# Second attention: one piece for the diagonal blocks of four heads in the scan, and one stage for the norm and the projections ahead of it

**Profiler page.** The page is one execution under the profiler, slowest core; times in us unless marked ns, Lnnn a source line. Parts: engine busy times, 40 slices in busy tenths (PEclk is TensorE's granted clock), DMA queues, the critical chain, the costliest instruction groups (busy, mean ns, idle before and its releaser), DMA issues. The chain is left out here.

```text
span 1791.9 us, 42720 instructions
## 1 busy us (share of the span) xinstructions
PE 1619.5 (90%) x14612; PEld 1011.7 (56%) x14612; DVE 1362.8 (76%) x2792; ACT 1090.8 (61%) x2092; POOL 690.1 (39%) x804
## 2 busy tenths in 40 slices
PE   3899999999999999999965848899999999986997
PEld 1577777877777877777852524333333333323555
DVE  3477877877877878878768657989898988836774
ACT  4566666666666666666645642266666666665553
POOL 1655555555545545545504126021212121224012
PEclk9899999999999999999996969899999999987999
DMA  4322111221211221211100030100000000000001
GB/s 138 93 52 49 47 41 45 49 50 45 49 41 44 50 50 44 50 41 44 41 1 1 1 109 9 19 13 16 14 15 16 14 17 12 10 1 1 1 13 36
DMA packets 53108, 61.85 MB, mean 35 GB/s; under 512 B 11345, under 2 KB 32018, under 8 KB 53010
## 3 DMA queue, kind: packets, MB, share of 16 engines
q1 hardware_dynamic: 53010, 60.55, 13.8%
HBM read 18.57 MB, written 2.10 MB: 12 GB/s over the span
## 5 line engine op out<-in xcount | busy, mean ns | idle before, releaser
L1705 ACT ACTIVATE a_prob<-psum 128x1024 f32<-128x1024 f32 (+3 forms) x384 | 290.8, 813 | 181.9 <-PE psum L1669 181.8
L1745 DVE TENSOR_REDUCE a_mx<-psum 128x1 f32<-128x512 f32 (+3 forms) x608 | 366.3, 655 | 35.7 <-PE psum L1651 23.4
L1737 POOL TENSOR_SCALAR_AFFINE_SELECT a_prob<-a_prob 128x256 f32<-128x256 f32 x256 | 102.5, 406 | 380.3 <-ACT a_prob L1705 377.6
L1648 PE MATMUL psum<-a_kd,a_qp 128*128 128x512 f16 (+3 forms) x768 | 226.3, 339 | 20.0 <-DVE a_mx L1745 6.4
L446 POOL TENSOR_TENSOR a_swp<-a_swp,a_sin 128x512 f32<-128x512 f32 x128 | 163.2, 1275 | 161.0 <-DMA a_swp<-a_lin 161.0
L802 DVE TENSOR_REDUCE a_nmax<-psum 128x1 f32<-128x1024 f32 (+7 forms) x256 | 191.0, 747 | 1.0 <-PE psum L517 1.0
L674 ACT ACTIVATE a_prob_big<-psum,a_nmax 128x1024 f32<-128x1024 f32 (+3 forms) x128 | 121.9, 952 | 103.2 <-DVE a_nmax L802 101.4
L1648 PEld LDWEIGHTS psum<-a_kd,a_qp 128*128 128x128 f16 x768 | 70.9, 98 | 194.2 <-DVE a_mx L1745 130.7
L1690 PE MATMUL psum<-a_prob,a_vg 128*32 128x512 f32 (+3 forms) x1536 | 164.5, 500 | 6.6 <-POOL a_prob L1737 5.9
L450 POOL TENSOR_TENSOR a_rope<-a_swp,a_cosd 128x512 f32<-128x512 f32 x128 | 164.0, 1281 | 12.5 <-POOL a_swp L446 4.8
L797 DVE TENSOR_TENSOR a_pt_lo_big<-psum,a_pt_hi_big 128x512 f16<-128x512 f32 (+3 forms) x256 | 138.4, 581 | 30.2 <-ACT a_pt_hi_big L669 30.2
(11 more groups left out here) (278 smaller groups left out, 4381.1 us busy)
## 6 DMA issues: line engine op xcount, KB each, us to landing
a_swp<-a_lin SPq DMA_DIRECT2D x256, 128.0 KB, 2.3
a_qp<-a_q_part SPq DMA_DIRECT2D x192, 16.0 KB
a_kd<-a_k_part SPq DMA_DIRECT2D x192, 16.0 KB
x<-_attn_hidden_states_dram SPq DMA_DIRECT2D x4, 512.0 KB, 5.7
a_w_raw<-in_L_attn_Wq_dram SPq DMA_DIRECT2D x16, 128.0 KB, 2.2
a_w_raw<-in_L_attn_Wk_dram SPq DMA_DIRECT2D x16, 128.0 KB, 2.3
a_w_raw<-in_L_attn_Wv_dram SPq DMA_DIRECT2D x16, 128.0 KB, 2.3
a_wo_raw<-in_L_attn_Wo_dram SPq DMA_DIRECT2D x1, 2048.0 KB
```

What stands on the lines that cost most here:

```text
L1648: last = pe.matmul(to[:, j * n:(j + 1) * n], qp[:, w % 3, t * P:(t + 1) * P], kd[:, w % 3, j0 + j, a:e], start=True, stop=not edge)
L1705: act.activation(prob_at(u, i)[:, 2 * pair:2 * pair + 2, a % BANK:a % BANK + e - a], c.psum[:, pair_of(u, i):pair_of(u, i) + 2, 0:e - a], ...
L1745: dve.tensor_reduce(mx[:, t, j0:j0 + per, a // BANK], work(("S", w, i))[:, 0:per * (e - a)].rearrange("p (j n) -> p j n", j=per), AX.X, AL ...
```

**Old kernel.**

| What | Value |
| --- | --- |
| median of three runs | 1792.9 us |
| profiled execution: its own time, its span | 1793.79 us, 1791.9 us |
| TensorE busy, share of the span | 1619.5 us, 90% |
| VectorE busy | 1362.8 us, 76% |
| ScalarE busy | 1090.8 us, 61% |
| GpSimd busy | 690.1 us, 39% |

**Computes.**

```python
x = L0_attn_hidden_states                      # (2, 1024, 256)
x = x + _layernorm(_L0_attn_ref(_layernorm(x), ...))   # 16 heads of 128, rope, causal
x = x + _layernorm(_L0_ffn_ref(_layernorm(x), ...))    # 256 -> 704 -> 256, ternary weights
x = x + _layernorm(_L1_attn_ref(_layernorm(x), wq, wk, wv, wo))
x = x + _layernorm(_L1_ffn_ref(_layernorm(x), ...))    # 256 -> 1024 -> 256

def _L1_attn_ref(x, wq, wk, wv, wo):           # 32 query heads of 8, 8 key/value heads
    q = (x @ wq).reshape(b, s, 32, 8).transpose(0, 2, 1, 3)
    k = (x @ wk).reshape(b, s, 8, 8).transpose(0, 2, 1, 3)
    v = (x @ wv).reshape(b, s, 8, 8).transpose(0, 2, 1, 3)
    q, k = _apply_rope(q, cos, sin), _apply_rope(k, cos, sin)
    k, v = jnp.repeat(k, 4, axis=1), jnp.repeat(v, 4, axis=1)
    scores = jnp.einsum('bhqd,bhkd->bhqk', q, k) / 8 ** 0.5
    scores = jnp.where(causal[None, None], scores, -jnp.inf)
    probs = jax.nn.softmax(scores, axis=-1)
    out = jnp.einsum('bhqk,bhkd->bhqd', probs, v)
    return out.transpose(0, 2, 1, 3).reshape(b, s, 256) @ wo
```

**Change tried.** Three things are edited. The constants' block no longer ends on the landing of x: each of the four loads has a semaphore of its own, and the first norm's statistics wait for them one by one. norm_and_turn and the projections of the second attention become one block: the norm, the transposes (now into two banks in turn), the weight splitting and the projections are interleaved by hand, v is made last, loops are unrolled, and the row of -1 in kd is written by four DMAs from a line that GpSimd fills, where VectorE added a column to kd. In the scan, the diagonal block of a query tile is cut off from the rest of its row of scores for all four heads and is one piece of 4 x 128 columns, whose mask product covers 512 columns and comes ahead of the four score products; the maxima of a tile come from up to three columns.

```diff
-    x_loaded, filled, selected = c.sem("x_loaded"), c.sem("filled"), c.sem("selected")
+    x_loaded = [c.sem(f"x_loaded{q}") for q in range(4)]
+    filled, selected = c.sem("filled"), c.sem("selected")
     with nc.Block() as block:
         @block.sync
         def _(sp):
             xv = x_in.rearrange("b (t p) d -> p (b t) d", p=P)
             for q in range(4):
-                sp.dma_start(c.x[:, 4 * q:4 * q + 4, :], xv[:, 4 * q:4 * q + 4, :]).then_inc(x_loaded, 16)
-            sp.wait_ge(x_loaded, 64)
+                sp.dma_start(c.x[:, 4 * q:4 * q + 4, :], xv[:, 4 * q:4 * q + 4, :]).then_inc(x_loaded[q], 16)
...
-                norm.statistics(dve, c.x, 0, FIRST)
+                def statistics(q):
+                    dve.wait_ge(x_loaded[q], 16)
+                    norm.statistics(dve, c.x, 4 * q, 4 * q + 4)
+
+                statistics(0)
                 norm.variance(dve, 0)
-                norm.statistics(dve, c.x, FIRST, 2 * FIRST)
+                statistics(1)
                 norm.normaliser(dve, 0)
-                norm.statistics(dve, c.x, 2 * FIRST, NT)
+                statistics(2)
+                statistics(3)
                 norm.variance(dve, 1)
                 norm.normaliser(dve, 1)
...
-            def with_weights(loads):
-                norm_and_turn(c, "mid2", Loads(lambda sp: (loads(sp), raw.load(sp))))
             wo_part = [c.sb(f"wo_part{i}", [P, KT, D], F16, wctx) for i in range(2)]
-            attention_1(c, ins, with_weights, wo_part)
+            attention_1(c, ins, raw.load, wo_part)
...
-        mx = sb("mx", [P, TB, J, 2])
+        mx = sb("mx", [P, TB, J, 3])
...
+            norm = Moments(c, "mid2", [(0, TPC), (TPC, NT)], pctx)
+            xn = psb("xn", [P, 4, 2, D])
+            xn_ready, turned, x_hi, x_lo = (sem(n) for n in ("xn_ready", "turned", "x_hi", "x_lo"))
+
+            def pair(m):
+                return slice(m * 2 * P, (m + 1) * 2 * P)
+
+            line_of_minus_ones = rope[:, :, :].bitcast(F16)[0:1, :, :]
+            line_made = sem("line_made")
+
+            def turn_bank(m):
+                return c.psum[:, 6 + m % 2, :].rearrange("p (k n) -> p k n", k=KT)
 
             with nc.Block() as block:
                 @block.sync
                 def _(sp):
+                    for n in "qkvo":
+                        sp.dma_start(raw[n][:, :, :], ins[f"L1_attn_w{n}"].rearrange("(k p) o -> p k o", p=P)).then_inc(loaded, 16)
+                    sp.dma_start(cos[:, :], ins["rope1_cos"]).then_inc(consts, 16)
+                    sp.dma_start(sin[:, :], ins["rope1_sin"]).then_inc(consts, 16)
+                    more_loads(sp)
+                    sp.wait_ge(line_made, 1)
                     sp.wait_ge(zeroed, 2)
-                    sp.wait_ge(lined, J)
+                    for j in range(J):
+                        row = j * R + 3 * HD1
+                        sp.dma_start(kd[row:row + 1, :, j, :], line_of_minus_ones).then_inc(lined, 16)
+                    sp.wait_ge(lined, 16 * J)
                     sp.wait_ge(lo_done, (CB - 1) * NJ + 2)
                     load_rows(sp, 0)
 
                 @block.gpsimd
                 def _(pool):
+                    pool.memset(line_of_minus_ones, -1.0).then_inc(line_made, 1)
                     pool.memset(kd[:, :, :, :].bitcast(F32), 0.0).then_inc(zeroed, 1)
...
+                    pool.wait_ge(lined, 16 * J)
+                    for ch in range(CH):
                         for m, (n, tile) in enumerate(jobs):
                             rows = 64 if n == "k" else P
                             pool.wait_ge(sin_done, ch * NJ + m + 1)
                             pool.wait_ge(cos_done, ch * NJ + m + 1)
+                            wait(pool, lo_done, (ch - 1) * NJ + m + 1)
                             pool.tensor_tensor(rope[0:rows, m, :], tcos[0:rows, m, :], tsin[0:rows, m, :], ALU.add).then_inc(rope_done, 1)
...
+                    norm.root(act, 0)
                     act.wait_ge(loaded, 64)
-                    for n in "qkvo":
+                    for n in "qk":
                         act.activation(part[n][0][:, :, :], raw[n][:, :, :], ACT.Copy, scale=WSCALE).then_inc(whi, 1)
-
+                    scale(0)
+                    scale(1)
+                    high(0)
+                    high(1)
                     act.wait_ge(wlo, 2)
-                    for n in "qk":
+                    for n in "kq":
                         for i in range(2):
                             for e in range(2):
                                 v = lambda w: w[:, :, :].rearrange("p k (o e) -> p k o e", e=2)
                                 act.activation(v(swapped[n][i])[:, :, :, e], v(part[n][i])[:, :, :, 1 - e],
                                                ACT.Copy).then_inc(wswap, 1)
+                    norm.root(act, 1)
+                    for n in "vo":
+                        act.activation(part[n][0][:, :, :], raw[n][:, :, :], ACT.Copy, scale=WSCALE).then_inc(whi, 1)
+                    scale(2)
+                    scale(3)
+                    high(2)
+                    high(3)
+                    scale(4)
+                    scale(5)
+                    rope_high(0)
+                    high(4)
+                    high(5)
+                    scale(6)
+                    scale(7)
+                    rope_high(1)
+                    high(6)
+                    high(7)
+                    rope_high(2)
+                    rope_high(3)
...
+                    def turn(m):
+                        pe.wait_ge(xn_ready, 2 * m + 2)
+                        wait(pe, x_lo, m - 1)
+                        for j in range(2):
+                            for k in range(KT):
+                                last = pe.transpose(c.psum[:, 6 + m % 2, k * 2 * P + j * P:k * 2 * P + (j + 1) * P],
+                                                    xn[:, m % 4, j, k * P:(k + 1) * P], c.ident[:, :])
+                        last.then_inc(turned, 1)
+
+                    def chunk(ch):
+                        tok = slice(ch * BANK, (ch + 1) * BANK)
+                        pe.wait_ge(x_lo, 2 * ch + 2)
...
+                    for m in range(4):
+                        turn(m)
+                    chunk(0)
+                    turn(4)
+                    turn(5)
+                    chunk(1)
+                    turn(6)
+                    turn(7)
+                    chunk(2)
+                    chunk(3)
+                    pe.wait_ge(wlo, 4)
...
-                    dve.wait_ge(consts, 48)
-                    dve.wait_ge(zeroed, 1)
-                    for j in range(J):
-                        rows = slice(j * R, (j + 1) * R)
-                        dve.tensor_scalar(kd[rows, :, j, :], kd[rows, :, j, :], minus_row[rows, 0:1], None, ALU.add).then_inc(lined, 1)
-                    dve.wait_ge(lined, J)
...
+                    norm.statistics(dve, c.x, 0, TPC)
+                    norm.variance(dve, 0)
+                    norm.statistics(dve, c.x, TPC, 2 * TPC)
+                    norm.normaliser(dve, 0)
+                    dve.wait_ge(loaded, 64)
+                    weight_low(0, "q")
+                    weight_low(1, "k")
+                    norm.statistics(dve, c.x, 2 * TPC, NT)
+                    norm.variance(dve, 1)
+                    low(0)
+                    low(1)
+                    norm.normaliser(dve, 1)
+                    weight_low(2, "v")
+                    weight_low(3, "o")
+                    dve.wait_ge(consts, 32)
+                    low(2)
+                    low(3)
+                    for ch in range(CH):
                         for m in range(NJ):
-                            turn_job(ch, cb, m)
+                            turn_job(ch, m)
                             if m == 2:
                                 low_part(ch, 0)
-                            elif not (isinstance(ch, int) and ch == 0):
+                            elif ch > 0:
                                 low_part(ch - 1, m + 1)
-
-                    chunk(0, 0)
-                    chunk(1, 1)
-                    with dve.Fori(1, B) as b:
-                        for cb in range(CB):
-                            chunk(b * CB + cb, cb)
+                            if m == 1 and ch in (1, 2):
+                                low(2 * ch + 2)
+                                low(2 * ch + 3)
...
         QK = []
         for t in range(TB):
-            for p0 in range((t * P) // BANK + 1):
-                n = min(BANK, (t + 1) * P - p0 * BANK)
-                per = J if n == P else BANK // n if n <= BANK // 2 else 1
-                QK += [(t, p0 * BANK, p0 * BANK + n, j, per) for j in range(0, J, per)]
+            for p0 in range(0, t * P, BANK):
+                n = min(BANK, t * P - p0)
+                per = BANK // n
+                QK += [(t, p0, p0 + n, j, per) for j in range(0, J, per)]
+            QK.append((t, t * P, (t + 1) * P, 0, J))
...
```

(119 more changed lines are left out.)

6 lines of the change are left out of this document (removed).

**After the run.** The kernel needs nearly the same time, 0.41% less.

The changed kernel takes 1786.98 us (median of seven runs, 1783.57 to 1788.76) against 1793.28 us for the kernel before (seven runs, 1791.9 to 1797.29): a ratio of 0.9959, 95% interval 0.9948 to 0.997. That is 6.3 us less, where the sum had 15. The time lies in the range, but the gain is less than half of the one forecast. The profiled execution took 1786.81 us, with a span of 1785.1 us.

The account below looks back on a forecast made before the run. The prediction took the seam as a chain through all engines, with TensorE setting the pace from the first projection matmul. Savings of 10 us (seam), 5 (start) and 0 (scan) summed to 15 us, giving 1778 us, range 1766 to 1788.

Parts of the forecast that it names:

- the seam: Second attention's norm to projections, a chain through all engines: one merged block was to save 10 us.
- first projection matmul: In the second attention: starts at about 1069 us in place of 1081.79, once four transposes are through, 12 us earlier.
- transposes: Four transposes of 1.1 us each now lie inside the second attention's projections, a cost against the saving.
- v products: Now made inside the second attention's projections, about 3 us, a cost against the saving.
- tail: After the last projection chunk: the old 4 us of rope and low part now overlap the v products.
- The start: First norm: waiting for each quarter of x brings the later tiles' factors from 19.75 to near 14 us, 5 us saved.
- The scan: Attention scan: same pieces, matmul widths and reduced elements, so 0 us, some us either way from the order of waits.
- late diagonal pieces: Scan, strongest opposing case: VectorE waits 1.5 us more in each of 16 units, 24 us, giving 1802 us; slower 0.07.

**Why the gain was less than half of the one forecast.**

The forecast was 15 us less, 10 of them from the seam, the stretch from the second attention's first norm statistics to the scan's first reduction; 6.3 us less were measured.

The main cause: by putting the norm and the projections of the second attention into one block, the change made GpSimd's long clears (of a line for the row of -1, of kd and of qp; 2.65, 5.21 and 2.65 us) run beside the norm's arithmetic, and a VectorE operation on four numbers per partition stood still behind them for 8.60 us (the hold), with the rest of the norm, the transposes and the projections behind it. With two operations of that norm written in a two-tensor form that was not held, and nothing else changed but the small tile that one of them reads, the kernel took 1778.3 us in place of 1787.0. With an explicit wait for the same clears put into that version it took 1786.25 us, and the changed kernel beside it on the same chip 1786.32 us.

Point by point:

- The seam was priced at 10 us, from a first projection matmul some 15.4 us after the first statistics (1069 against 1053.65). This step failed. The matmul came 23.3 us after them, where the kernel before has 28.1: 4.8 us earlier in place of 12.8. The whole seam went from 67.6 to only 64.9 us: 2.7 us. The sum has no term for GpSimd's clears, which no semaphore ties to the norm.
- The rest of the seam went about as priced: from the first projection matmul to the end of the last low part of q it takes 2.6 us more than before, where the forecast's terms (4.4 us of transposes and 3 of v products more, 4 of tail less) give 3.4. With 12.8 us for the earlier matmul these terms add up to 9.4 us, a little less than the 10 that were counted.
- Without the hold the seam is 59.9 us long, a gain of 7.7 us. Over the four traces in which VectorE stood behind the clears (the changed kernel twice, with the old scan, with the explicit wait) the seam took 64.9, 65.3, 66.8 and 67.2 us, so the hold costs 4.9 to 7.3 us on the path.
- The hold lasted 8.6 us and cost less there, because something lay under it: without the hold ScalarE waits 3.66 us for the landing of the four weights, until 6.2 us after the first statistics. This landing, the second thing that the sum left out, goes with a first projection matmul at 17.3 us in place of 15.4. With the clears moved instead, the weights had landed 0.8 us sooner after the statistics, and the matmul came 0.8 us sooner too, at 16.5. No run loaded the weights earlier.
- By the medians, the version without the hold is 8.7 us faster than the changed one; the seam shows 4.9 to 7.3 us of it. The rest lies in stretches whose code is the same and whose length varies from one trace to the next: from the first attention's first bias operation to the one of the next head, the six traces with the new start took 51.8 to 55.0 us. Why these vary was not tried.
- The start was priced at 5 us and came out so: the first norm's later factors were ready at 14.7 us in place of 19.75, and the first attention's first bias operation started at 29.0 us in place of 34.0, to 0.1 us, in all six traces with the new start. Not all of it lasted: by the beginning of the seam the lead over the one trace of the kernel before was 2.6 us in the changed kernel and up to 6.6 in the others, with the variation just named.
- The scan was priced at 0 with some us either way, from equal counts of pieces, widths and reduced elements. The reductions did cost the same (683 and 682 ns), but a unit takes 28.95 us in place of 29.07, 1.7 us over 14 units; with the old scan put back it is 29.06. The feared late diagonal pieces (1.5 us more in a unit) did not come. Which of the changed order's waits gives the 0.12 us was not isolated.

The hold could have been read from the kernel before. There VectorE wrote the row of -1 with four one-tensor scalar operations while GpSimd cleared qp. By line, of the kernel before, durations in ns as minimum, median and maximum:

```profile
L1518 DVE TENSOR_SCALAR a_kd<-a_kd,a_minus_row x4: 1276/1596/3559, 1080.1 to 1086.9; 32x3072 f16<-32x3072 f16 x4
```

Four equal operations should not take 1276 and 3559 ns. The timeline of GpSimd in the kernel before:

```profile
1079.93 2.66 POOL L1431 MEMSET a_qp<- 128x3072 f16 x1
```

The first of the four was due at 1080.10, just after this clear began, and 3559 - 1276 = 2283 ns is near what was left of the clear, 2.49 us.

The two-tensor form is not free of such holds: the clears only write. At the end of the stage, in the kernel after, VectorE's low part, with two inputs in SBUF, runs beside GpSimd's rope addition, which reads SBUF, and takes 1.76 us where the same operation takes 0.69 us 2 us later. GpSimd:

```profile
1111.12 1.66 POOL L1454 TENSOR_TENSOR a_rope<-a_tcos,a_tsin 128x512 f32<-128x512 f32 x1 [0.94 <-DVE a_tsin L1585]
```

VectorE:

```profile
1111.56 1.76 DVE L1593 TENSOR_TENSOR a_q_part<-a_rope,a_q_part 128x512 f16<-128x512 f32 x1
1113.48 0.69 DVE L1593 TENSOR_TENSOR a_q_part<-a_rope,a_q_part 128x512 f16<-128x512 f32 x1
```

No run took this one away, so that the addition holds it is read from the two spans alone, and what it costs is not shown.

The Trainium skill describes such a hold: "SBUF — State Buffer", section "SBUF: two separate sides", says that VectorE and GpSimd share one pair of SBUF ports under an exclusive lock, which concerns a VectorE operation in a two-port mode, or one with two SBUF inputs only against a GpSimd operation that reads SBUF, and that the loser blocks fully. The traces agree on who is held, as far as they go (no row shows in which mode an operation ran): the one-tensor form was held for 8.60 us beside clears, which read nothing; two-tensor forms took 0.15 to 0.17 us beside them, and 1.76 us beside an addition that reads. The page gives the ports to one operation for its whole instruction. Here the operation was due at 1052.82 us and did not get in when one clear followed another at 1053.6 and 1058.7, but only near 1061.4; by the trace, the hold was as long as the rest of three clears, and the measurement decides. It was not the whole run of clears: a fourth followed at 1061.34 with no wait between, and the operation did not stand behind that one. Why the third boundary let it in and the first two did not is open.

**What to carry to other kernels.**

When stages are merged, list which long operations of one engine now run beside which short ones of another, and look for pairs that share a resource without a semaphore; the chain of waits does not name them. A tiny operation with an absurd duration, ending where an operation of another engine ends, is the sign, and a spread between equal operations shows it before the merge. Here the form of the held operation was the better thing to change: moving the clears instead removed the hold too, but made the row of -1 late, and the kernel took 1782.7 us in place of 1778.3. Of these 4.4 us only 1.2 lie in the seam (61.1 us in place of 59.9); the rest is of the size by which stretches with the same code vary.

**What the runs showed of the hardware.**

- A one-tensor scalar operation of VectorE on 128x4 numbers took 8.60 us beside GpSimd's clears of SBUF, in the changed kernel twice and with the old scan. In the version with the other forms, two-tensor operations and reciprocals took 0.15 to 0.18 us beside the same clears, and four statistics together 1.40 us, as elsewhere.
- The hold went past two boundaries between clears and ended at the third, although another clear followed there. Whether a gap between GpSimd's instructions would have ended it sooner was not tried.
- A two-tensor operation of VectorE took 1.76 us in place of 0.69 beside an addition of GpSimd that reads SBUF, in the changed kernel; with the clears moved, another took 2.31 us beside three such additions in a row.
- From 1051 to 1074 us of the changed kernel TensorE ran only 16 transposes, 3.8 us busy, and the granted clock was 0.50 of full speed, that is 1.2 GHz. The first projection matmuls follow each other at 0.43 us at that clock (1074.33, 1074.76); from 1075.7 us on, at 2.4 GHz, they follow each other at 0.22 us (1075.72, 1075.94).
